# Two-layer graph network on one core: the layer norm of 41 node chunks moved, eight slots for sums, two pairs of product banks, another order on TensorE

### What does this kernel compute?

```python
h = max(layernorm(x), 0)                       # x: 50000 x 128, float32
for l in range(2):
    m = relu(h[src] + edge_attr)               # 50000 edges, dst sorted
    # one mean for each of 8 edge types and each node, each type times its own 128x128 matrix
    mean = segment_sum(m, etype * n + dst) / max(count, 1)
    out = einsum('rnd,rdo->no', mean, weight[l])
    h = out + h @ root[l] + bias[l]
    h = batch_norm(h, gamma[l], beta[l])       # over all nodes
    if l == 0: h = relu(h)
out = x + h
```

### What does the change do?

The chunks normalised beside the first edge loop become 41: all but the eight `HELD` ones, whose rows lie in freed gather slots. 34 more groups of the first edge loop, the even ones from 26 on, get a half chunk; the ring of half chunks has 7 slots for 4. In the first node stage the sums have 8 slots for 4 (four of them in memory that the edge loop used), the products alternate between `ps_o` and `ps_y`, and TensorE's order in a step is rows of chunk c, product of c-1, sums of c-2, where it was product of c-1, sums of c-3, rows of c. VectorE's and ScalarE's loops follow that order; the eight held chunks are still normalised there. The second layer keeps its order.

```diff
-    EARLY = [c for c in range(NC) if c % 2 == 1]
+    EARLY = [c for c in range(NC) if c not in HELD]
     NE = 2 * len(EARLY)
-    ES = 4
+    ES = 7
+    RI = 2 * SLOTS
...
+    WITH_HALF = sorted(list(range(3, NG - 1, 2)) + list(range(26, 26 + 2 * (NE - 48), 2)))
...
     def early_half(g):
-        k = g // 2 - 1
-        return k if g % 2 == 1 and 0 <= k < NE else None
+        return WITH_HALF.index(g) if g in WITH_HALF else None
...
+        def acc_at(l, c):
+            s = c % (RI, SLOTS)[l]
+            if s < SLOTS:
+                return ac[:, s, :, :]
+            return mk_mem[:, (s - SLOTS) * CW * D:(s - SLOTS + 1) * CW * D].rearrange("p (c d) -> p c d", d=D)
...
+        def own_banks(l, c):
+            return (ps_o, ps_y)[c % 2 if l == 0 else 0]
...
 # SyncE, node stage
-                    wait(sp, sT_ps, l * NC + c - SLOTS + 1)
                     if l == 0:
-                        wait(sp, h1_out[s], 16 * (c // SLOTS))
-                    table_dma(sp, ac[:, s, :, :], acc[l], c, ac_in[s], True)
+                        wait(sp, sT_ps, c - RI + 1)
+                        wait(sp, rows_out[c % RI], 16 * (c // RI))
+                        table_dma(sp, acc_at(0, c), acc[0], c, ac_in[c % RI], True)
...
 # VectorE, node stage
-                for c in range(NC + 4):
-                    if l == 0 and c < NC and c not in EARLY:
-                        row_stats(c)
-                    if 0 <= c - 2 < NC:
-                        add_own(c - 2)
-                    if l == 0 and c < NC and c not in EARLY:
-                        row_scales(c)
-                    if c >= 4:
-                        features(c - 4)
+                if l == 0:
+                    for c in range(-3, NC + 2):
+                        if c + 2 in HELD:
+                            row_scales(c + 2)
+                        if c + 3 in HELD:
+                            row_stats(c + 3)
+                        if 0 <= c - 1 < NC:
+                            add_own(c - 1)
+                        if c >= 2:
+                            features(c - 2)
...
 # ScalarE, node stage
-                for c in range(NC + 3):
-                    if l == 0:
-                        if c < NC and c not in EARLY:
-                            act.wait_ge(nve_ready, late_chunks(c) + 1)
-                            a_.activation(sd[:, :], ve[:, :], ACT.Sqrt).then_inc(nsd_ready, 1)
-                        if 0 <= c - 1 < NC:
-                            own_rows(c - 1)
+                if l == 0:
+                    for c in range(-3, NC + 2):
+                        if 0 <= c < NC:
+                            own_rows(c)
                         if 0 <= c - 2 < NC:
                             store_sums(c - 2)
-                        if c < NC and c not in EARLY:
-                            rows_scaled(c)
+                        if c + 2 in HELD:
+                            rows_scaled(c + 2)
...
 # TensorE, node stage
-                        before = [k for k in ROWS[1] if k < c] if l == 1 else list(range(c))
-                        if before or l == 1:
-                            pe.wait_ge(sum_ready, 2 * (l * NC + (before[-1] if before else -1)) + q + 1)
+                        if l == 0:
+                            wait(pe, sum_ready, 2 * (c - 2) + q + 1)
...
-                            last = te.matmul(ps_o[q][:, j * D:(j + 1) * D], ht[:, u % 2, k:k + D], root_sb[:, l * D:(l + 1) * D],
+                            last = te.matmul(own_banks(l, c)[q][:, j * D:(j + 1) * D], ht[:, u % 2, k:k + D], root_sb[:, l * D:(l + 1) * D],
...
-                for c in range(NC + 3):
-                    if l == 1 and c < NC and c not in OWN_FIRST:
+                behind = (2, 3)[l]
+                for c in range(NC + behind):
+                    if c < NC and (l == 0 or c not in OWN_FIRST):
                         rows_turned(c)
                     if 0 <= c - 1 < NC and (l == 0 or c - 1 not in OWN_FIRST):
                         own_product(c - 1)
-                    if c >= 3:
-                        sums_turned(c - 3)
-                    if l == 0 and c < NC:
-                        rows_turned(c)
+                    if c >= behind:
+                        sums_turned(c - behind)
```

More of the change, by code:

```diff
@@ L101, in gnn_kernel @@
     assert 6 + 4 * 2 * len(OWN_FIRST) <= NG
+    WITH_HALF = sorted(list(range(3, NG - 1, 2)) + list(range(26, 26 + 2 * (NE - 48), 2)))
+    assert len(WITH_HALF) == NE and WITH_HALF[-1] < NG - 1
     def early_half(g):
-        k = g // 2 - 1
-        return k if g % 2 == 1 and 0 <= k < NE else None
-    assert 2 * (NE - 1) + 3 < NG - 1
+        return WITH_HALF.index(g) if g in WITH_HALF else None
     ARENA = KEPT * CW * D
@@ L262, in gnn_kernel @@
         assert flags_from + R * FE <= used["arena"]
+        eh_more = early([P, ES - SLOTS, H, D])
         tm_inv = ob[:, OB - 1, :, :]
@@ L281, in gnn_kernel, with eh_at @@
         eh = spare[:, :, :].rearrange("p a (b c d) -> p (a b) c d", b=2, d=D)
+        def eh_at(k):
+            s = k % ES
+            return eh[:, s, :, :] if s < SLOTS else eh_more[:, s - SLOTS, :, :]
         bstat = sb("bstat", [P, NC * 2, 6])
@@ L340, in sums_last @@
             return kept[:, c - KEPT, :] if spilled(c) else sums_at(c)
-        XS = 8
+        XS = SLOTS + 1
         def x_last(c):
@@ L429, in gnn_kernel @@
         first_ready = sem("first_ready")
-        ac_in = [sem(f"ac_in{s}") for s in range(SLOTS)]
+        ac_in = [sem(f"ac_in{s}") for s in range(RI)]
         eh_in = [sem(f"eh_in{s}") for s in range(ES)]
@@ L441, in gnn_kernel @@
         sum_ready = sem("sum_ready")
-        h1_out = [sem(f"h1_out{s}") for s in range(SLOTS)]
+        rows_out = [sem(f"rows_out{s}") for s in range(RI)]
         sT_ps = sem("sT_ps")
@@ L456, in gnn_kernel @@
         f_ready = sem("f_ready")
-        f_out = [sem(f"f_out{s}") for s in range(SLOTS)]
+        f_out = rows_out[:SLOTS]
         block = ctx.enter_context(nc.Block())
@@ L517, in tiles_done, with out_count, all_stored @@
             return sum(len(tiles(k % NG)) for k in range(gg % ring, gg + 1, ring))
-        def chunk_uses(c):
-            return c // SLOTS + 1
+        def out_count(c):
+            s = c % SLOTS
+            return 16 * (len(range(s, NC, RI)) + sum(len(row_parts(k)) for k in range(s, c + 1, SLOTS)))
+        def all_stored(eng):
+            for s in range(RI):
+                eng.wait_ge(rows_out[s], 16 * len(range(s, NC, RI)))
         def xb_parts(g):
@@ L583, in half_out @@
                 sp.dma_start(bass.AP(hn_tab.tensor, half_rows(k) * D, [[CW * D, P], [1, H * D]]),
-                             eh[:, k % ES, :, :].rearrange("p c d -> p (c d)")).then_inc(eh_out[k % ES], 16)
+                             eh_at(k).rearrange("p c d -> p (c d)")).then_inc(eh_out[k % ES], 16)
             for l in range(L):
@@ L593, in _ @@
                         wait(sp, eh_out[k % ES], 16 * (k // ES))
-                        sp.dma_start(eh[:, k % ES, :, :], bass.AP(x.tensor, half_rows(k) * D, [[CW * D, P], [1, H * D]])
+                        sp.dma_start(eh_at(k), bass.AP(x.tensor, half_rows(k) * D, [[CW * D, P], [1, H * D]])
                                      .rearrange("p (c d) -> p c d", d=D)).then_inc(eh_in[k % ES], 16)
@@ L610, in _ @@
                         if i == 0:
-                            for s in range(SLOTS):
-                                last = max(k for k in range(NC) if k % SLOTS == s)
-                                sp.wait_ge(h1_out[s], 16 * chunk_uses(last))
+                            all_stored(sp)
                         else:
@@ L648, in _ @@
                         node_rows(ROWS[l].index(c + AHEAD))
-                    wait(sp, sT_ps, l * NC + c - SLOTS + 1)
                     if l == 0:
-                        wait(sp, h1_out[s], 16 * (c // SLOTS))
-                    table_dma(sp, ac[:, s, :, :], acc[l], c, ac_in[s], True)
+                        wait(sp, sT_ps, c - RI + 1)
+                        wait(sp, rows_out[c % RI], 16 * (c // RI))
+                        table_dma(sp, acc_at(0, c), acc[0], c, ac_in[c % RI], True)
+                    else:
+                        wait(sp, sT_ps, NC + c - SLOTS + 1)
+                        table_dma(sp, acc_at(1, c), acc[1], c, ac_in[s], True)
             sp.wait_ge(hT_ps, turned_count(1, NC - 1))
@@ L659, in _ @@
                 if SLOTS <= c < SLOTS + SPILLED:
-                    sp.wait_ge(f_out[c % SLOTS], 16)
+                    sp.wait_ge(f_out[c % SLOTS], out_count(c - SLOTS))
                 elif c >= SLOTS + SPILLED:
@@ L670, in _ @@
                 last = max(k for k in range(NC) if k % SLOTS == s)
-                sp.wait_ge(f_out[s], 16 * sum(len(row_parts(k)) for k in range(s, NC, SLOTS)))
+                sp.wait_ge(f_out[s], out_count(last))
         @block.gpsimd
@@ L744, in layers @@
                     else:
-                        for s in range(SLOTS):
```

(77 more changed lines are left out.)

### Where does the old version spend its time?

How to read it: one execution, slowest core, us unless ns; L and a number is a source line. 1 busy time by engine, 2 the same in 40 slices (tenths; PEclk the granted TensorE clock), 3 DMA queues, 4 the chain that set the end, 5 groups by cost and what they waited for, 6 DMA issues and landing times. The chain is left out here.

```text
span 3047.1 us, 51180 instructions
## 1 busy us (share of the span) xinstructions
PE 2479.6 (81%) x19360; PEld 2331.6 (77%) x19360; DVE 1967.4 (65%) x5168; ACT 1005.5 (33%) x2117; POOL 1583.5 (52%) x1590
## 2 busy tenths in 40 slices
PE   2388888888888888878758888888888888898966
PEld 1388778787888878777758888888888888888955
DVE  7576666666676666577765656565666656647754
ACT  0233333333433343355511121212222211125655
POOL 7566666666666666400056666666666666650000
PEclk9699989999999999999979999899999989899976
DMA  9533333333333333388822222222222222217879
GB/s 349 204 126 113 111 106 115 111 110 122 108 118 109 106 105 98 126 300 300 292 66 74 71 66 74 70 73 64 75 72 76 64 65 65 74 62 263 323 309 408
DMA packets 232917, 422.03 MB, mean 139 GB/s; under 512 B 38083, under 2 KB 143134, under 8 KB 232668
## 3 DMA queue, kind: packets, MB, share of 16 engines
q1 hardware_dynamic: 160086, 233.75, 22.9%
q0 software_dynamic: 50496, 103.39, 11.4%
q10 hardware_dynamic: 22086, 81.56, 6.7%
HBM read 248.07 MB, written 170.49 MB: 137 GB/s over the span
## 5 line engine op out<-in xcount | busy, mean ns | idle before, releaser
L1402 PE MATMUL ps_y<-arena 128*128 128x128 f32 x11032 | 1558.1, 290 | 263.9 <-issue 231.7
L1402 PEld LDWEIGHTS ps_y<-arena 128*128 128x128 f32 x11032 | 1433.9, 204 | 324.7 <-issue 292.9
L707 POOL DMA_INDIRECT acc<-arena x788 | 782.9, 994 | 664.3 <-ACT arena L1213 367.4
L1007 DVE SCALAR_TENSOR_TENSOR arena<-ps_s,arena 128x512 f32<-128x512 f32 (+1 forms) x1386 | 842.6, 678 | 402.9 <-remote 205.6
L696 POOL DMA_INDIRECT arena<-h_rows,arena x394 | 397.8, 1010 | 364.0 <-DMA h_rows<-chunk_mem 244.3
L696 POOL DMA_INDIRECT arena<-in_x_dram,arena x394 | 397.8, 1010 | 126.5 <-issue 118.6
L1192 ACT ACTIVATE arena<-ps_y 128x512 f32<-128x512 f32 (+1 forms) x198 | 117.8, 595 | 935.6 <-remote 603.1
L1403 PE MATMUL ps_y<-arena 128*128 128x128 f32 x1576 | 329.8, 290 | 24.4 <-issue 23.9
L1184 ACT ACTIVATE arena<-ps_t 128x512 f32<-128x512 f32 (+1 forms) x198 | 116.1, 586 | 543.9 <-remote 395.3
L1403 PEld LDWEIGHTS ps_y<-arena 128*128 128x128 f32 x1576 | 258.5, 205 | 34.7 <-issue 34.6
L1019 DVE TENSOR_SCALAR arena<-arena 128x128 f32<-128x128 f32 x788 | 221.1, 354 | 59.6 <-remote 57.5
(11 more groups left out here) (186 smaller groups left out, 2092.4 us busy)
## 6 DMA issues: line engine op xcount, KB each, us to landing
chunk_mem<-acc SPq DMA_DIRECT2D x98, 512.0 KB, 4.6
arena<-in_edge_attr_dram SPq DMA_DIRECT2D x190, 256.0 KB
acc<-arena ACTq DMA_DIRECT2D x28, 896.0 KB
acc<-arena SPq DMA_DIRECT2D x28, 896.0 KB
h_rows<-chunk_mem ACTq DMA_DIRECT2D x49, 512.0 KB, 6.6
arena<-in_x_dram SPq DMA_DIRECT2D x45, 512.0 KB, 9.8
chunk_mem<-h_rows SPq DMA_DIRECT2D x40, 512.0 KB
out_dram<-arena ACTq DMA_DIRECT2D x38, 512.0 KB, 8.9
```

Source lines behind the costliest of these rows:

```text
L707: pool.indirect_dma_start(out=acc[l], out_offset=at(idx_t[:, t:t + 1]), in_=ob[:, gg % OB, t // NG, :], in_offset=None, **how).then_inc(sc ...
L1007: ins = v.scalar_tensor_tensor(mk[:, gg % MK, r, 0:n], ps_type[gg % 2][:, 0:n], float(r), mt[:, gg % MT, 0:n], ALU.is_equal, ALU.mult)
L1402: te.matmul(ps_y[gg % 2][:, c], mk[:, gg % MK, r, c], w_sb[l][:, r * D:(r + 1) * D], start=r == 0, stop=False)
```

### How long did it take before?

| what | value |
|---|---|
| median of 3 runs | 3060.82 us |
| the profiled execution, its span | 3048.88 us, 3047.1 us |
| first layer: last message product's sum copied out | 1270.0 us |
| first layer: first sum of a node chunk (add on VectorE) | 1284.16 us |
| second layer: first gather of a stored sum | 1524.11 us |
| busy over the span: TensorE, VectorE, ScalarE, GpSimd | 81%, 65%, 33%, 52% |
| edge loop: `bn_stats`, `bn_aggr` of four rows on VectorE | 0.87 us, 0.38 us |
| TensorE's longest-named wait in the edge loop, 400 to 1200 us | 82.3 us, on its own issue |

### What happened to the run time?

Change in run time: -1.8%.

The changed kernel takes 3005.36 us (median of 9 runs, 2995.67 to 3022.0) where the kernel before takes 3060.79 us (10 runs): a ratio of 0.9818, with a 95% interval of 0.9794 to 0.9841, or 55 us less. The profiled execution took 2997.9 us against 3047.1 us.

A forecast was written before the change was run, and what follows sets the result against it. It took the first node stage to be bound by transfers after the change, and the edge loop by TensorE. The sum was 3061 - 40 (stage) + 6 (added half chunks) = 3027 us, range 3008 to 3046 us.

The forecast's parts named there:

- a loop of dependent steps, with no engine full: First node stage: no engine full; turn, copy, multiply, add, one pair of product banks and alternate layer norms give 4.91 us a chunk.
- The transfers come first ... I take 4.1 us.: First node stage after the change: transfers bound it at 3.7 to 4.4 us a chunk, 4.1 taken; gain about 40 us.
- About 6 us: First edge loop: 34 added half chunks mostly hide, as TensorE is the limit there; 6 us charged.
- The rival on the other side: Edge loop: all 3 us of each added half show, 34 cost 102 us, total 3123 us; chance of slower 0.05.
- the move of the layer norm: First node stage: layer norm leaves the dependent loop for 17 chunks; no size of its own within the 40 us gain.
- -40 + 6: Whole kernel: 40 us gained in the first node stage, 6 us charged for added half chunks, from 3061 to 3027 us.

### Why was the prediction wrong?

**Main cause.** In the first node stage TensorE turned a chunk's rows and then came straight to their product, so that in every chunk it stood still while ScalarE copied them. With another order, in which the product of the chunk before, the turning of earlier sums and the turning of the next rows fill that time, the stage runs at TensorE's own pace: 3.53 us a chunk instead of 4.91, and 190.1 us instead of 257.0. Putting TensorE's old order back alone, with all else changed (VectorE's statistics one step later to fit), made the stage 231.0 us and the kernel 3043.0 us: some 41 of the 67 us that the stage gained hang on the order. The gap in the trace is of the size of the gain: with the old order weight loading stands idle for 0.93 us per chunk ahead of the product, waiting for ScalarE's copy (0.69 us as the matmuls show it), and the spacing differs by 4.48 - 3.53 = 0.95 us. The Trainium skill (PSUM — Partial Sum Buffer, section Engine vs sequencer instructions) states that matmuls start and complete in program order; the trace agrees, in that this gap stayed empty until the program put other work there.

**That the stage was a loop of dependent steps, with no engine full: right.** TensorE was 79% busy there and VectorE 80%; TensorE is now 99.4%. The loop that held it was turn, copy, multiply. The one pair of product banks, which I counted in it, did not matter: in TensorE's old order the chunks are 4.48 us apart with one pair of banks and with two.

**The step that failed: "The transfers come first ... I take 4.1 us."** I expected memory to hold the stage at 3.7 to 4.4 us a chunk, took 4.1 and so credited the change with 40 us. That term was mis-sized: the chunks are 3.53 us apart, and the stage gained 66.9 us. Both bandwidths that I worked with were too low. I took the last pass's 400 GB/s at a DMA share of 0.99 as what memory can give, but that is an average over a window that holds the pass's slower start and end. From 2950 to 3030 us the same pass of the kernel before moved 419 GB/s at a share of 1.03, and the changed stage now moves 418. At 418 GB/s a chunk of 1.49 MB takes 3.56 us, and my own sum would have been 3061 - 66 + 6 = 3001 us, beside the 3005 measured. And I scaled 304 GB/s at a share of 0.90 up to 338 GB/s; but the share did not tell what was left: 308 GB/s showed 0.91, 329 GB/s showed 0.90 with TensorE's old order, and 418 GB/s showed 1.03. The Trainium skill (DMA: Bandwidth & Descriptors, Specifications) gives 435 GB/s for the fabric and about 358 GB/s as a core's share of device memory; with one core at work the trace is well above the second and just below the first. By the first figure a chunk of 1.49 MB takes 3.4 us, an estimate under TensorE's 3.53; by the second 4.2 us, which the trace contradicts.

What sets the pace now is TensorE, at the 3.53 us that the second node stage had shown and that I named and set aside: it is 99.4% busy, and in the steady part of the stage VectorE's adds wait for products and not for sums. The transfers' own floor of 3.56 us lies as close to TensorE's 3.6 us on average by coincidence: the second node stage, which stores no sums, could not have shown it.

**"About 6 us" for the added half chunks: the size holds as far as it can be told.** The first edge loop ended 8.0 us later in the profiled pair; leaving out the 34 halves alone (17 chunks then go unnormalised) gave 2998.6 us against 3005.4 us, with overlapping intervals. (The halves' work was forecast as 58 us of ScalarE and 43 us of VectorE; the sentence names the two in the other order.) The added 15 us of VectorE and 24 us of ScalarE in each 400 us of edge loop are hidden almost wholly behind TensorE. The rival on the other side, in which all of some 3 us of each half shows, is off by a factor of some fifteen.

**That the move of the layer norm earns part of the stage's gain: true only in the old order.** Moved alone, it shortened the stage by 14.7 us and the kernel from 3061.1 to 3053.5 us, a ratio of 0.9983 whose interval holds 1. In the new order its worth is smaller still: its work done once more in the stage cost 7.1 us there and 5.8 us between the medians, whose intervals overlap, since VectorE, then full at 98.6%, was only just behind TensorE (7.54 against 7.06 us for two chunks). Against that stand some 6 us in the edge loop. So by these runs the move about pays for itself and no more. The run with the work done once more worked on memory that needed no load; the new order with the layer norm really left in the stage, loads of x ahead of it included, was not tried.

**The slots and the banks, for which I gave no separate numbers.** In the new order, with four slots instead of eight, the stage took 206.2 us, 16.1 more, as VectorE waited for sums to be loaded: the eight slots are what lets memory keep up with the new order. With one pair of banks it took 190.7 us, and the kernel's ratio was 0.9811 against 0.9818: the second pair earns nothing that shows.

Taken one after the other, the steps make up the whole gain: 14.7 us for the layer norm moved, 11.3 us for slots, banks and the new loops of VectorE and ScalarE (242.3 to 231.0 us, both in TensorE's old order), 40.9 us for TensorE's order. Of the 11.3 us some 7 lie at the eight held chunks: with the old loops each took 5.33 us instead of 4.48, and with the new ones, which do their layer norm two to three steps ahead, they take 4.48 too. The rest lies at the stage's start, and no run here splits it. Taken in another order the steps would have other sizes, since each is worth something only when another no longer binds.

The total: -40 + 6 was forecast, and the trace shows -66.9 + 8.0. That makes 59 us. The profiled spans differ by 49 us, as the second edge loop, which is the same in both, was some 10 us longer in the later one; the medians differ by 55.

### What carries over to other kernels?

When an engine waits in every step for another one to hand back its own output, put other work of that engine, which does not need the copy, between the two before moving work off the others: here the order alone held 41 of 67 us, and moving work away alone held 15. Take an engine's floor from a stage of the same program that does the same work at its best pace, and memory's from the flat part of a stage that is full of transfers, not from an average over its start and not from a bandwidth scaled by a busy share. After such a step look at what is next in line: memory needed eight slots to keep the pace, and VectorE would have been full 0.24 us a chunk later.

### What did the runs show of the hardware?

- One core moved 418 GB/s over 100 us, two parts loads and one part stores of 4 KB rows, beside a TensorE that was 99.4% busy at full clock. The last pass of the kernel before, half loads and half stores, moved 419 GB/s over 80 us, at a granted clock of 0.63. The DMA share does not rise in proportion: 0.91 at 308 GB/s (before), 0.93 at 325 (layer norm moved alone), 0.90 at 329 (old order), 0.98 at 368 (four slots), 1.03 at 418 (changed).
- The second edge loop, the same in all these kernels, took 1207.1 us before, 1207.1 with the old order, 1216.7 changed, 1217.9 with the layer norm moved alone, 1219.5 with its work done once more and 1215.9 without the halves, at a granted clock of 0.91 to 0.93. What decides which stays open; a single pair of profiles can mislead by 10 us.
- A second chip took 3118.48 us for the kernel before, 1.9% more than 3061.05 us. The node stage, at full clock, is no longer there: 190.67 us for the changed kernel with one pair of banks, 190.09 us for the changed kernel on the first chip. The edge loops are longer: the first ended at 1306 and 1314 us instead of 1279.
